# Row sums weighted by gamma taken in the edge stage, a ring of 9 gather buffers with 13 chunks gathered first, and new row shares in the dense stage of a graph kernel

### What does this kernel compute?

```python
gate = silu(edge_attr @ W1.T + b1) @ W2.T + b2
gate = gate + sum(emb[z[src]] * (emb[z[dst]] @ adaptW.T), axis=-1, keepdims=True)
cw = where(d < 6, 0.5 * (cos(pi * d / 6) + 1), 0)      # d: edge_weight
mj = node_vec[dst]
msg = gate * x[dst] * (cw * mj)[:, None]
agg = segment_sum(msg, src, N) / clip(segment_sum(mj, src, N), 1e-8)[:, None]
h = layernorm(x + agg) * gamma + beta                  # over the 48 channels
out = layernorm(x + h)
```

### What was edited?

Three things change. First, the sum over a row of gamma times the centred value, which TensorE subtracts as a mean, no longer comes from a row sum over 816 elements in the dense stage: the edge stage makes it for the messages (a 50th column of `rhs` and of `sums`) and for the node features (`project`, four operations on VectorE in each chunk from the fifth on, into `xg`), and the dense stage puts the two together on 17 or 34 columns. Second, VectorE's small dense operations are spread over two turns, and the shares move: GpSimd multiplies 9 rows by gamma in place of 11 (`GA`), ScalarE scales 12 output rows in place of 14 (`OC`), VectorE takes the others. Third, the ring of gather buffers has 9 in place of 12, and 13 chunks in place of 12 are gathered before the first scatter. The table `tri` becomes bf16, the dense loop has one round less, and `vsum` lies in the arena.

```diff
-TG = 12
-AHEAD = 12
+TG = 9
+AHEAD = 13
...
-S = H + 1
+S = H + 2
...
+XP = 9
...
-OC = 14
+OC = 12
...
-GA = 11
+GA = 9
...
-        tri = carve(C * P)
+        tri = carve(C * P, BF16)
...
+            link(V.reduce_sum(bsum[:, :, :], gam[:, :, :], axis=AX_X))
+            link(V.scalar_tensor_tensor(p_gc, bsum[:, :, :].broadcast_to([P, 1, H]), -1.0 / H, gam[:, :, :], ALU.mult, ALU.add))
...
+            def project(lo, n, m, part, done=None):
+
+                if part == 0:
+                    dve.wait_ge(s_xd, n + 1)
+                    dve.wait_ge(s_mv, done)
+                    if m > n:
+                        dve.wait_ge(s_xg, 2 * m)
+                    V.tensor_tensor(p_gx, xc[:, bass.ds(lo, XP), :], p_gc.broadcast_to([P, XP, H]), ALU.mult).then_inc(s_gx, 1)
+                elif part == 1:
+                    dve.wait_ge(s_gx, 2 * m + 1)
+                    V.reduce_sum(xg[:, bass.ds(lo, XP), :], p_gx, axis=AX_X).then_inc(s_xg, 1)
+                elif part == 2:
+                    dve.wait_ge(s_xg, 2 * m + 1)
+                    V.tensor_tensor(p_gx[:, 0:CJ - XP, :], xc[:, bass.ds(lo + XP, CJ - XP), :],
+                                    p_gc.broadcast_to([P, CJ - XP, H]), ALU.mult).then_inc(s_gx, 1)
+                else:
+                    dve.wait_ge(s_gx, 2 * m + 2)
+                    V.reduce_sum(xg[:, bass.ds(lo + XP, CJ - XP), :], p_gx[:, 0:CJ - XP, :], axis=AX_X).then_inc(s_xg, 1)
...
                 select(c, f, 0)
+                if held:
+                    project(n * CJ, n, n, 0, c)
                 compare(c, f, 0)
+                if held:
+                    project(n * CJ, n, n, 1)
                 select(c, f, 1)
+                if held:
+                    project(n * CJ, n, n, 2)
...
                 last.then_inc(s_ad, 1)
+                if held:
+                    project(n * CJ, n, n, 3)
...
+                V.tensor_tensor(p_gx[:, 0:C, :], msg[:, :, :], p_gc.broadcast_to([P, C, H]), ALU.mult).then_inc(s_gm, 1)
                 V.reduce_sum(p_ms, msg[:, :, :], axis=AX_X).then_inc(s_m2, 1)
...
+                dve.wait_ge(s_gm, c + 1)
+                V.reduce_sum(rhs[:, :, H + 1:S], p_gx[:, 0:C, :], axis=AX_X).then_inc(s_mv, 1)
...
-                if on(4):
-                    k, q, h = n - 4, (f - 4) % TRING, (f - 4) % 2
-                    dve.wait_ge(s_v, k + 1)
-                    dve.wait_ge(s_vd, k + 1)
...
-                    V.reduce_sum(vsum[h][:, :, :], y_t[q], axis=AX_X).then_inc(s_vs, 1)
...
+                def column(k, g, a, b):
...
+                    V.tensor_tensor(p_vr[:, a * CJ:b * CJ, :], agg_all[:, (r + a) * CJ:(r + b) * CJ, H + 1:S],
+                                    p_rt[h][:, a * CJ:b * CJ, :], ALU.mult).then_inc(s_vr, b - a)
+
+                def projected(k, g, a, b):
...
+                    V.tensor_tensor(p_vx[h][:, a * CJ:b * CJ, :], xg[:, bass.ds(k * CJ, (b - a) * CJ), :],
+                                    p_vr[:, a * CJ:b * CJ, :], ALU.add).then_inc(s_vx, b - a)
...
+                if fresh:
+                    total(n + 1, f + 1, 0, 2)
...
+                if pair:
+                    column(n, f, 0, 2)
...
+                if fresh:
+                    invert(n + 1, f + 1, 0, 2)
...
+                if pair:
+                    projected(n, f, 0, 2)
...
+                if on(2):
...
+                    V.tensor_tensor(vsum[q], p_vx[h][:, i * CJ:(i + 1) * CJ, :], rs[f % 2][:, 0:CJ, :],
+                                    ALU.mult).then_inc(s_vs, 1)
...
+                pe.wait_ge(s_vs, k + 1)
+                pe.sem_inc(s_pe, 1)
+                for a, b in SPLIT:
+                    mm(row_z(w, a, b), mean_w[:, :], vsum[q][:, a:b, :].broadcast_to([P, b - a, H]), start=False, stop=False)
                 pe.wait_ge(s_v, k + 1)
                 pe.wait_ge(s_vd, k + 1)
                 pe.sem_inc(s_pe, 1)
                 for a, b in SPLIT:
-                    last = mm(row_z(w, a, b), identf[:, :], y_t[q][:, a:b, :], start=False, stop=False)
+                    last = mm(row_z(w, a, b), identf[:, :], y_t[q][:, a:b, :], start=False, stop=True)
```

More of the change, by code:

```diff
@@ L74 @@
 SET_PHASE = 10
-SET_VTS = 42
-SET_TOTAL = 48
+SET_VTS = 44
+SET_TOTAL = 50
 TRAIL = 9
 FIRST = 13
-OC = 14
+OC = 12
 OC_END = (8, 0)
-GA = 11
+GA = 9
 ZRING = 3
@@ L164, in gnn_resnorm @@
         xsum = carve3(2 * CJ, 1)
+        xg_at = at[0]
+        xg = carve3(XJ, 1)
         srcf, trash, cw, zcol = carve(NT), carve(NT), carve(NT), carve(NT)
         zdiff = carve3(ZK, ZW, BF16)
-        tri = carve(C * P)
+        tri = carve(C * P, BF16)
         ident = carve(P, BF16)
@@ L185, in gnn_resnorm @@
         sq = carve3(2 * CJ, H)
+        vsum = [carve3(CJ, 1) for _ in range(TRING)]
+        assert at[0] <= xg_at
         gam = sb("gam", [P, 1, H], F32)
@@ L199, in gnn_resnorm @@
         bet_part = sb("bet_part", [P, 1, H], BF16)
-        vsum = [sb(f"vsum{n}", [P, CJ, 1], F32) for n in range(2)]
         ps = [ctx.enter_context(nc.psum_tensor(f"ps{n}", [P, 2, 512], F32)) for n in range(4)]
@@ L206, in gnn_resnorm @@
         p_agg = ps[2][:, 0, :]
-        p_xs = ps[2][:, 1, 0:CJ].rearrange("p (j k) -> p j k", k=1)
-        p_ms = ps[2][:, 1, 32:32 + C].rearrange("p (j k) -> p j k", k=1)
+        p_gx = ps[2][:, 1, 0:XP * H].rearrange("p (j k) -> p j k", k=H)
+        p_xs = ps[2][:, 1, XP * H:XP * H + CJ].rearrange("p (j k) -> p j k", k=1)
+        p_ms = ps[2][:, 1, XP * H + CJ:XP * H + CJ + C].rearrange("p (j k) -> p j k", k=1)
+        p_gc = ps[2][:, 1, 512 - H:512].rearrange("p (j k) -> p j k", k=H)
+        assert XP * H + CJ + C <= 512 - H
         p_look = [ps[3][:, n, :] for n in range(2)]
@@ L212, in gnn_resnorm @@
         p_rm = ps[ZRING][:, 0, 128:128 + 2 * CJ].rearrange("p (j k) -> p j k", k=1)
+        p_vr = ps[ZRING][:, 1, 64:64 + 2 * CJ].rearrange("p (j k) -> p j k", k=1)
+        p_vx = [ps[ZRING][:, 1, 128 + 64 * n:128 + 64 * n + 2 * CJ].rearrange("p (j k) -> p j k", k=1) for n in range(2)]
         p_rt = [ps[ZRING][:, n, 0:2 * CJ].rearrange("p (j k) -> p j k", k=1) for n in range(2)]
@@ L261, in gnn_resnorm @@
         s_xd = sem("s_xd")
+        s_gx = sem("s_gx")
+        s_xg = sem("s_xg")
+        s_gm = sem("s_gm")
+        s_mv = sem("s_mv")
         s_agg = [sem(f"s_agg{q}") for q in range(TRING)]
         s_out = [sem(f"s_out{q}") for q in range(TRING)]
-        s_rm, s_rt, s_t, s_y, s_q1, s_q2, s_ss, s_sd, s_rs, s_u, s_v, s_vs, s_pv, s_z, s_o, s_op = (
+        s_rm, s_rt, s_t, s_y, s_q1, s_q2, s_ss, s_sd, s_rs, s_u, s_v, s_vs, s_z, s_o, s_op = (
             sem(n) for n in ("s_rm", "s_rt", "s_t", "s_y", "s_q1", "s_q2", "s_ss", "s_sd", "s_rs", "s_u", "s_v", "s_vs",
-                             "s_pv", "s_z", "s_o", "s_op"))
+                             "s_z", "s_o", "s_op"))
         s_gam, s_vd = sem("s_gam"), sem("s_vd")
+        s_vr, s_vx = sem("s_vr"), sem("s_vx")
         block = ctx.enter_context(nc.Block())
@@ L293, in turns @@
                 body(n, n, lambda lag, n=n: n >= lag)
-            with eng.Fori(0, (NST - TPEEL) // UNROLL) as i:
+            with eng.Fori(0, (NST - TPEEL) // UNROLL - 1) as i:
                 for k in range(UNROLL):
                     body(i * UNROLL + (TPEEL + k), TPEEL + k, lambda lag: True)
-            for n in range(NST, NST + LAST):
+            for n in range(NST - UNROLL, NST + LAST):
                 body(n, n, lambda lag, n=n: n - lag < NST)
@@ L358, in fetch @@
                     sp.wait_ge(s_t, k - (TRING - 1))
+                    sp.wait_ge(s_vr, k - (TRING - 1))
                 for a, b in ((0, CJ // 2), (CJ // 2, CJ)):
@@ L380, in _ @@
             sp.wait_ge(s_t, last - (TRING - 1))
+            sp.wait_ge(s_vr, last - (TRING - 1))
             sp.dma_start(agg_t[q][:, 0:CJ - 1, :], sums_v[:, last * CJ:NJ, :]).then_inc(s_agg[q], 16)
@@ L704, in compare @@
                     last.then_inc(s_mask, 1)
+            def project(lo, n, m, part, done=None):
[15 more added lines that the diff above has]
+                    V.reduce_sum(xg[:, bass.ds(lo + XP, CJ - XP), :], p_gx[:, 0:CJ - XP, :], axis=AX_X).then_inc(s_xg, 1)
             def chunk(c, f, more=True):
                 r, w = f % RING, f % TG
+                held = f >= PEEL
+                n = c - PEEL
                 if more:
@@ L747, in chunk @@
                 dve.wait_ge(s_m1, c + 1)
+                if held:
+                    dve.wait_ge(s_xg, 2 * (n + 1))
+                if f >= 1:
+                    dve.wait_ge(s_mv, c)
+                V.tensor_tensor(p_gx[:, 0:C, :], msg[:, :, :], p_gc.broadcast_to([P, C, H]), ALU.mult).then_inc(s_gm, 1)
                 V.reduce_sum(p_ms, msg[:, :, :], axis=AX_X).then_inc(s_m2, 1)
@@ L767, in _, with total @@
                                    xc[:, lo:XJ, :], ALU.mult, ALU.add).then_inc(s_xd, 1)
+            for i in range(2):
+                for part in range(4):
+                    project(XLOOP + i * CJ, NCH - PEEL, NCH - PEEL + i, part, NCH)
```

(81 more changed lines are left out.)

### What does the profiler show before the change?

How to read it: one execution, slowest core, us unless ns; L and a number is a source line. 1 busy time by engine, 2 the same in 40 slices (tenths; PEclk the granted TensorE clock), 3 DMA queues, 4 the chain that set the end, 5 groups by cost and what they waited for, 6 DMA issues and landing times. The chain is left out here.

```text
span 881.0 us, 13548 instructions
## 1 busy us (share of the span) xinstructions
PE 645.9 (73%) x3490; PEld 506.4 (57%) x3490; DVE 612.0 (69%) x2092; ACT 484.4 (55%) x1404; POOL 724.3 (82%) x544
## 2 busy tenths in 40 slices
PE   0667866677886856788756785768409999999996
PEld 0557865666775755677655684758205444544453
DVE  5574966666676666667555563656348999999995
ACT  0545644454455445445443452433117999999997
POOL 7777888888888888888888878877659999999993
PEclk9986667666667588666665556566659999999999
DMA  7996544444444444444443444342253555554532
GB/s 247 416 406 169 105 85 87 76 75 72 86 86 86 86 77 73 73 85 87 85 86 51 85 71 65 52 69 15 10 158 115 187 182 182 181 182 170 186 114 114
DMA packets 76096, 106.47 MB, mean 121 GB/s; under 512 B 36978, under 2 KB 55938, under 8 KB 74242
## 3 DMA queue, kind: packets, MB, share of 16 engines
q1 hardware_dynamic: 40416, 94.75, 32.1%
q0 software_dynamic: 34496, 9.96, 15.6%
q10 hardware_dynamic: 1122, 1.04, 0.4%
HBM read 61.92 MB, written 43.79 MB: 120 GB/s over the span
## 5 line engine op out<-in xcount | busy, mean ns | idle before, releaser
L442 POOL DMA_INDIRECT sums<-arena x196 | 313.9, 1602 | 71.3 <-issue 57.9
L428 POOL DMA_INDIRECT arena<-in_table,arena x196 | 193.0, 984 | 59.7 <-issue 50.9
L912 PE MATMUL ps<-arena 128*128 128x196 bf16 x784 | 129.3, 354 | 93.5 <-ACT arena L500 93.3
L925 PEld LDWEIGHTS ps<-arena 128*128 128x128 f32 x980 | 172.4, 267 | 12.3 <-DVE arena L754 3.6
L912 PEld LDWEIGHTS ps<-arena 128*128 128x128 bf16 x784 | 107.7, 142 | 107.4 <-ACT arena L500 99.8
L925 PE MATMUL ps<-arena 128*128 128x49 f32 x980 | 166.0, 343 | 3.5 <-DVE arena L754 3.5
L500 ACT ACTIVATE arena<-arena 128x512 bf16<-128x512 int32 x196 | 129.7, 712 | 26.4 <-DMA arena<-in_attr 14.0
L565 ACT ACTIVATE arena<-ps,rs 128x48 f32<-128x48 f32 x624 | 125.4, 376 | 0.2 <-DVE arena L846 0.2
L507 ACT ACTIVATE arena<-ps,arena 128x512 bf16<-128x512 f32 x49 | 33.6, 686 | 152.5 <-PE ps L870 152.5
L700 DVE SCALAR_TENSOR_TENSOR arena<-arena 128x128 f32<-128x128 int32 x196 | 99.8, 546 | 0.0
L683 DVE SCALAR_TENSOR_TENSOR ps<-arena,ps 128x196 f32<-128x196 f32 x196 | 74.6, 421 | 33.8 <-PE ps L912 33.6
(11 more groups left out here) (105 smaller groups left out, 1095.8 us busy)
## 6 DMA issues: line engine op xcount, KB each, us to landing
sums<-xc SPq DMA_DIRECT2D x14, 1372.0 KB
out<-arena SPq DMA_DIRECT2D x45, 408.0 KB, 2.4
xc<-in_x SPq DMA_DIRECT2D x44, 408.0 KB, 4.5
arena<-in_src_row SPq DMA_DIRECT2D x49, 256.0 KB, 3.3
arena<-sums SPq DMA_DIRECT2D x45, 220.5 KB, 2.7
arena<-sums SPq DMA_DIRECT2D x45, 196.0 KB, 2.5
arena<-in_attr SPq DMA_DIRECT2D x49, 80.0 KB, 4.0
arena<-in_table,arena POOLq DMA_INDIRECT x196, 4.0
```

The source lines that it names most:

```text
L428: pool.indirect_dma_start(tg[r][:, t, :], None, table, bass.IndirectOffsetOnAxis(ap=cols[:, g:g + 1], axis=0)).then_inc(s_tg[r], 16)
L442: pool.indirect_dma_start(sums, bass.IndirectOffsetOnAxis(ap=idx[r][:, t:t + 1], axis=0), agg[q][:, t, :], None, compute_op=ALU.add).then_ ...
L912: last = mm(p_look[g][:, b * ZW:(b + 1) * ZW], above[f % 2][:, k, t * P:(t + 1) * P], zdiff[:, k, :], start=(k == 0), stop=(k == ZK - 1))
L925: last = mm(p_agg[:, k * S:(k + 1) * S], mk[:, o:o + P], rhs[:, t, :], start=(t == k), stop=(t == C - 1))
```

### What were the times without the change?

| what | before |
|---|---|
| median of three runs | 882.70 us |
| profiled execution, its own time | 882.79 us |
| its span in the profile | 881.0 us |
| mean granted TensorE clock, share of full speed | 0.756 |
| busy: GpSimd, TensorE, VectorE, ScalarE | 724.3, 645.9, 612.0, 484.4 us |
| first scatter, first dense operation on GpSimd | 69.06, 648.14 us |

### What was expected?

GpSimd was taken to set the pace in the edge stage and its three operations the dense turn, with TensorE limiting the gain there; 882.7 + 16 (edge waits) - 9 (dense stage) = 890 us, range 882.5 to 896.

### What happened to the run time?

New time over old: 1.0122, so slower.

The changed kernel takes 893.36 us (median of 4 runs, 892.71 to 894.67) against 882.62 us before: a ratio of 1.0122, 95% interval 1.0106 to 1.0138, so 10.7 us slower. The profiled execution took 892.82 us, with a span of 890.7 us against 881.0. The loss lies before the dense stage. GpSimd's first dense addition starts at 662.09 us in place of 648.14, 14.0 us later; from there to the end of the span it is 228.6 us in place of 232.9, 4.3 us shorter.

What follows compares the result with a forecast made beforehand.

Steps and rivals of the forecast that it cites:

- GpSimd sets the pace of the edge stage, so a wait there counts in full: Edge stage: GpSimd issues gathers and scatters only 0.3 us apart, 196 of each remain, so new GpSimd waiting is what counts.
- The wait for chunk 3: Before scatter 0: gather of chunk 12 waits for chunk 3's message, 66 to 78 us, in place of 3.3; about 9 lost.
- Three later waits: Gathers of chunks 13, 14, 15 wait for messages of chunks 4, 5, 6: near 3.6, 2.3 and 1.1 us, or 7.
- The edge stage 16 us later: End of the edge stage: about 16 us later, from about 9 at the first wait and 7 at the next three.
- VectorE's added work fits into its idle time: Edge stage: VectorE's added operations, near 2.6 us a chunk, fit its 2.6 us idle wait and 0.8 us wait for TensorE.
- The dense stage 9 us shorter: Dense stage: 8 us gained over 46 turns, and 1 more at the end, taken off the time as 9.
- TensorE allows about 0.18 a turn: 46 turns give 8 us: Dense turns of about 4.65 us: GpSimd's gamma product shrinks 0.24 us, but TensorE, busy 98%, allows about 0.18; 8 us gained.
- the 1 us forecast for the end: End of the dense stage: 1 us more gained as the row sum leaves the last chain.

### Why was the prediction right, and where its sizes were off?

The kernel went from 882.6 to 893.4 us. The main cause is GpSimd waiting for messages at the start, 21.1 us in four gathers, as forecast. With 13 chunks gathered first into 9 buffers, the gather of chunk 12 needs the buffer of chunk 3 back before the first scatter. Shown by two runs: with 12 chunks gathered first and all else as changed the kernel took 877.6 us in place of 893.4, and the kernel before, with a ring of 9 and 13 chunks first and nothing else, went from 882.4 to 896.2 us.

Point by point:

- **GpSimd sets the pace of the edge stage, so a wait there counts in full: right.** Its busy and idle time up to the dense stage grew by 14.1 us, and the dense stage started 14.0 us later.
- **The wait for chunk 3, forecast as 66 to 78 us: right, 65.5 to 79.2.** The message is late because in ScalarE's program the comparison for chunk 4 stands ahead of the scaling that chunk 3's message needs, and the load for chunk 4 is issued behind the clearing of `sums`: in the kernel before it was issued at 40.3 us and ScalarE, after 14.01 us of waiting, went on at 69.9, where the median of such loads is 4.0 us from issue to landing. No run moved this load, so that the clearing holds it is read from the trace and not shown by an edit. The Trainium skill's page DMA: Bandwidth & Descriptors (Queues, rings and completion order) says that each DMA engine takes descriptors in the order of its ring; the late landing here, some 26 us behind the median, agrees with it.
- **Three later waits, forecast as 3.6, 2.3 and 1.1 us: right, 3.9, 2.5 and 1.3** beyond the usual 0.3. They fall off because no gather, then one, then two were issued between the scatter and the gather that waits.
- **The edge stage 16 us later: 14.0.** The waits alone would have given 18.1 (21.1 less the 3.0 that stood there before): 10.4 at the first, where about 9 was forecast, and 7.7 at the others, where 7 was. Some 4 us came back where the prediction had no term: 5.6 us in scatters that ran 1573 ns on average in place of 1602, against 1.5 us more in the gathers. That the sum of 16 came out near 14 is in part luck. All four kernels with the new VectorE program have such scatters (308 to 310 us in all), and with the ring and the first gathers alone changed they took 313.2; what makes them shorter stays open.
- **VectorE's added work fits into its idle time: right.** VectorE is 97.7 us more busy over the span. Its wait for the landing of a scatter fell from 51.2 to 19.1 us between 200 and 400 us, and with 12 chunks first the edge stage ended 1.1 us earlier than before the change.
- **The dense stage 9 us shorter: mis-sized, 4.3.** The step that failed is "TensorE allows about 0.18 a turn: 46 turns give 8 us". It took the room that the fullest engine leaves as what the turn will gain, and looked at no chain across engines. Nor does its 0.18 follow from the busy 98% that it names: 2% of a turn of 4.65 us is 0.09. The change moved y (the normalized rows times gamma) to the last part of TensorE's step, behind the mean, and released its buffer only after it. From there VectorE's product into that buffer, its reciprocal and scaling, ScalarE's 12 scalings and TensorE's next start make a chain of 4.67 us, which binds in every second turn: turns near 4.46 and 4.66 us in alternation, not 4.47, and 45 turns took 206.5 us in place of 210.4. With y put ahead of the mean again the chain went, but VectorE's product by gamma, which the change had set behind the reciprocal of the totals, then held TensorE: 45 turns took 204.8 us. With that product moved ahead too they took 201.0, nearly every step started 4.47 us after the last, the stage was 9.0 us shorter than before the change, and the kernel took 889.4 us. So 0.18 a turn was what TensorE's own work allows, and the change's own order kept half of the 9 us back. Of the 1 us forecast for the end 0.4 showed: from GpSimd's last addition to the end of the span it was 22.1 us in place of 22.5, and 22.9 in the kernel with both repairs.

The sum was 16 less 9, where 14 less 4.3 was measured in the profiles, 9.7 us of span; the medians lie 10.7 apart. Both terms came out smaller than forecast, the gain by more, so the loss was larger than the 7 us forecast.

### What carries over to other kernels?

A ring of buffers and a number of items fetched ahead belong together: when more are fetched ahead than the ring holds, follow the first reuse back to the work that frees the buffer, and see whether that work can be done at all before the stage starts. With 13 gathered into 9 buffers it hung on a load issued behind the clearing; one chunk fewer was worth 15.8 us.

When work is taken off the engine that sets a turn, the turn falls to the next limit, which may be a chain over several engines and not the next-fullest engine. Before crediting the gain, follow the release of each buffer from the last reader to the next writer and add up that loop. Here two turns of different length in alternation were its mark in the trace.

### What did the runs show of the hardware?

- A load of 80 KB that SyncE issued behind its bulk writes landed some 26 us later than the median of such loads, and ScalarE stood 14.0 us for it.
- A y or mean part of TensorE's dense step, 816 columns in fp32, takes 1.37 us start to start at a granted clock of 1.00, and a whole step 4.47 us. The Trainium skill's page FP8 and Floating Point Precision (TensorE Precision Notes) gives four passes for true fp32; the estimate by it, 816 x 4 / 2.4 GHz = 1.36 us, agrees with the measured part.
- The scatters' mean of 1602 ns became 1573 (longest 3152 and 2076 ns) in the kernel with a busier VectorE and rows of 200 in place of 196 bytes; no run here tells why.
